# Slice attention as one pipeline over 40 chunks, and a combined product in the Fourier layers

### What is the reference?

```python
# Fourier operator, for each of 4 layers (12 x 12 modes, 32 channels)
x1 = fourier_layer(h, fw[i])                 # rfft2, product by mode, irfft2
x1 = relu(conv1x1(x1, w1_w[i], w1_b[i]))
h = h + conv1x1(x1, w2_w[i], w2_b[i])

# slice attention: B = 8, N = 576 tokens, H = 8 heads, G = 64 slices of 64 features
fx_mid = (x @ W_fx + b_fx).reshape(B, N, H, D).transpose(0, 2, 1, 3)
x_mid = (x @ W_x + b_x).reshape(B, N, H, D).transpose(0, 2, 1, 3)
slice_weights = softmax((x_mid @ W_slice + b_slice) / temp, axis=-1)
slice_norm = slice_weights.sum(axis=2)
slice_token = einsum('bhnc,bhng->bhgc', fx_mid, slice_weights)
slice_token = slice_token / (slice_norm[..., None] + 1e-05)
q, k, v = slice_token @ W_q, slice_token @ W_k, slice_token @ W_v
attn = softmax(einsum('bhgc,bhkc->bhgk', q, k) * SCALE, axis=-1)
out_slice = einsum('bhgk,bhkc->bhgc', attn, v)
out_x = einsum('bhgc,bhng->bhnc', out_slice, slice_weights)
return out_x.transpose(0, 2, 1, 3).reshape(B, N, INNER) @ W_out + b_out
# h = h + this; then the layer norm of the next attention
```

### Which lines change?

Fourier layers: the transposes of the ReLU's output and its 48-column product with the forward cosine and sine table become one product with the identity and the table side by side (176 columns); one tile of the ReLU's output is the stationary operand of both. Its PSUM tile is moved in two parts. The later forward steps take six parts of four instead of four of six. In the last layer the inverse product is done with its operands exchanged, so that it comes out transposed.

Slice stage: one schedule unrolled over 40 chunks and 14 further steps, with the steps of the attention, the output and the norm of earlier batches placed between the chunks. The exponential of a chunk is eight activations, one for each head, from PSUM with the negated maximum as bias and the sum as second result. Pooling has the tokens as stationary operand and 512 columns of slice weights. Products of the weights (W_q with W_k and W_fx, W_v with W_out and W_fx) are made once, ahead. The output is computed transposed for two batches on two halves of the columns and turned back. The norm behind the stage is in the schedule, and the loads of the weights are issued in the stage ahead. Below, removed lines of the slice stage and most of its attention steps are left out.

```diff
...
@@ -158,8 +158,8 @@
 
 
 def fno_steps():
-    steps = [("proj", 1), ("modes", 3), ("mix1", 6), ("inv_x", 6), ("turn_y", 8), ("inv_y", 16), ("turn_r", 16),
-             ("fwd_y", 8), ("turn_x", 6), ("fwd_x", 4), ("mix2", 4)]
+    steps = [("proj", 1), ("modes", 3), ("mix1", 6), ("inv_x", 6), ("turn_y", 8), ("inv_y", 16), ("both", 32),
+             ("turn_x", 6), ("fwd_x", 6), ("mix2", 6)]
     first, owners = {}, []
     for name, n in steps:
...
 
-        fy = sb("fy", [128, 48]); fx = sb("fx", [128, 48]); bx = sb("bx", [128, 128]); by = sb("by", [96, 2, 128])
-        ident = sb("ident", [128, 128])
+        turn_fy = sb("turn_fy", [128, 176]); fx = sb("fx", [128, 48]); bx = sb("bx", [128, 128]); by = sb("by", [96, 2, 128])
+        ident = turn_fy[:, 0:128]; fy = turn_fy[:, 128:176]
...
             for k, src in mine("inv_y", 16):
                 out = relu_u[:, 2 * k:2 * k + 2, :].rearrange("p a n -> p (a n)")
+                if last:
+                    out = r_t[:, k % 8, :].rearrange("p (j g n) -> p g j n", j=2, g=2)
+                    src = src.rearrange("p (g j n) -> p g j n", g=2, j=2)
                 if me == "v":
                     nc.vector.tensor_scalar(out, src, 0.0, None, ALU.max).then_inc(done, 1)
                 else:
                     nc.scalar.activation(out, src, ACT.Relu).then_inc(done, 1)
-            for k, src in mine("turn_r", 16):
-                move(r_t[:, k % 8, :], src).then_inc(done, 1)
             if last:
                 return
-            for k, src in mine("fwd_y", 8):
-                g, x0 = k // 4, 16 * (k % 4)
-                move(g_y[:, g, :, x0:x0 + 16, :].rearrange("p k x c -> p x k c"),
-                     src[:, 0:384].rearrange("p (x k c) -> p x k c", x=16, c=2)).then_inc(done, 1)
+            for x, src in mine("both", 32):
+                new = src[:, 0:352].rearrange("p (g n) -> p g n", g=2)
+                move(r_t[:, x // 2 % 8, 256 * (x % 2):256 * (x % 2) + 256].rearrange("p (g n) -> p g n", g=2), new[:, :, 0:128])
+                move(g_y[:, :, x, :], new[:, :, 128:176]).then_inc(done, 1)
...
                                                 t_x[:, g, 4 * x4:4 * x4 + 4, :, :].rearrange("p x k c -> p (x k c)"), ident[:])
                     i.then_inc(s_full, 1)
 
-                for k in range(16):
-                    emptied(pe, l, FIRST["turn_y"] + k // 2)
-                    out = fill("inv_y", k)
-                    for j in range(2):
-                        i = mm(out[:, 256 * j:256 * j + 256], by[:, j, :], t_y[:, k, :], start=True, stop=True)
-                    i.then_inc(s_full, 1)
                 def project(k):
-                    emptied(pe, l, FIRST["turn_r"] + k)
+                    if last:
+                        emptied(pe, l, FIRST["inv_y"] + k)
+                    else:
+                        for x in (2 * k, 2 * k + 1):
+                            emptied(pe, l, FIRST["both"] + x)
                     at = 128 * (k // 2 % 4)
                     for j in range(4):
                         i = mm(mid[32 * j:32 * j + 32, k // 8, at:at + 128], proj[:, k % 2, :], r_t[:, k % 8, 128 * j:128 * j + 128],
@@ -530,43 +532,49 @@
                     return i
 
                 for k in range(16):
-                    emptied(pe, l, FIRST["inv_y"] + k)
-                    out = fill("turn_r", k)
-                    for j in range(4):
-                        xh, g = 2 * k + j // 2, j % 2
-                        i = nc.tensor.transpose(out[:, 128 * j:128 * j + 128], relu_u[:, xh, 128 * g:128 * g + 128], ident[:])
+                    emptied(pe, l, FIRST["turn_y"] + k // 2)
+                    out = fill("inv_y", k)
+                    for j in range(2):
+                        at = slice(256 * j, 256 * j + 256)
+                        if last:
+                            i = mm(out[:, at], t_y[:, k, 128 * j:128 * j + 128], by[:].rearrange("p j n -> p (j n)"), start=True, stop=True)
+                        else:
+                            i = mm(out[:, at], by[:, j, :], t_y[:, k, :], start=True, stop=True)
                     i.then_inc(s_full, 1)
-                    if k >= 2:
+                    if last and k >= 2:
                         project(k - 2)
+                if not last:
+                    for x in range(32):
+                        emptied(pe, l, FIRST["inv_y"] + x // 2)
+                        out = fill("both", x)
+                        for g in range(2):
+                            i = mm(out[:, 176 * g:176 * g + 176], relu_u[:, x, 128 * g:128 * g + 128], turn_fy[:], start=True, stop=True)
+                        i.then_inc(s_full, 1)
+                        if x % 2 and x >= 5:
+                            project(x // 2 - 2)
                 project(14)
                 project(15).then_inc(s_layer, 1)
...
+            for t, a in sw.loads:
+                sp.dma_start(t, a).then_inc(sw.loaded, 16)
...
+def slice_stage(nc, d, sw, res, xn, xt, ident):
...
+    CHUNKS = 5 * B
+    PAIRS = B // 2
+    H = T // 2
+    W = 5
+    LAG = 2
+    END = CHUNKS + 14
+    RING = 6
+
+    def at(s):
+
+
+        return [(b, s - 5 * b - 7) for b in range(B) if 0 <= s - 5 * b - 7 <= 5]
+
+    def pair_at(s):
+        return [(P, s - 10 * P - 18) for P in range(PAIRS) if 0 <= s - 10 * P - 18 <= 5]
+
+    fills, owner = [], []
+    for s in range(END):
+        if s < CHUNKS:
+            fills.append(("logit", s))
+        for b, r in at(s):
+            fills += {1: [("u", b), ("vo", b)], 2: [("score", b)], 4: [("turn_a", b)], 5: [("ow", b)]}.get(r, [])
+        for P, q in pair_at(s):
+            fills += {0: [("out", P, 0), ("out", P, 1)], 1: [("back", P, 0), ("back", P, 1)], 4: [("xt", 2 * P, 0), ("xt", 2 * P, 1)],
+                      5: [("xt", 2 * P + 1, 0), ("xt", 2 * P + 1, 1)]}.get(q, [])
+        if 0 <= s - LAG < CHUNKS:
+            fills.append(("turn_w", s - LAG))
+    owner = ["v" if f[0] in ("score", "back") else "a" for f in fills]
...
+            def centre(s):
+                _, _, r = chunk(s)
+                k = s % W
+                src = heads(bank_of(("logit", s))[0:r, :])
+                v.wait_ge(*full(("logit", s)))
+                nc.vector.tensor_reduce(mx[0:r, k, :], src, AX, ALU.max).then_inc(s_mx, 1)
+                v.wait_ge(s_mx, s + 1)
+                if s >= W:
+                    v.wait_ge(*emptied(("logit", s - W)))
+                nc.vector.tensor_scalar(nmx[0:r, k, :], mx[0:r, k, :], -1.0, None, ALU.mult).then_inc(s_nmx, 1)
+
+            def divide(s):
+                _, _, r = chunk(s)
+                k = s % W
+                v.wait_ge(*emptied(("logit", s)))
+                nc.vector.reciprocal(rs[0:r, k, :], sm[0:r, k, :]).then_inc(s_rs, 1)
+                v.wait_ge(s_rs, s + 1)
+                nc.vector.tensor_tensor(heads(w[0:r, k, :]), heads(w[0:r, k, :]), rs[0:r, k, :, None].broadcast_to([r, 8, S]), ALU.mult).then_inc(s_prob, 1)
+
+            def slices(b):
+                k = b % 2
+                v.wait_ge(s_pool, 5 * b + 5)
+                nc.vector.tensor_scalar(norm[S:128, :], pool_bank[S:128, k, :], 1e-5, None, ALU.add).then_inc(s_norm, 1)
+                v.wait_ge(s_norm, b + 1)
+                nc.vector.reciprocal(rnorm[S:128, :], norm[S:128, :]).then_inc(s_rnorm, 1)
+                v.wait_ge(s_rnorm, b + 1)
+                nc.vector.tensor_copy(rnorm[0:S, :], rnorm[S:128, :]).then_inc(s_moved, 1)
+                v.wait_ge(s_moved, b + 1)
+                if b >= 2:
+                    v.wait_ge(*full(("score", b - 2)))
+                nc.vector.tensor_tensor(pt[:, k, :], pool_bank[:, k, :], rnorm[:], ALU.mult).then_inc(s_pt, 1)
+
...
...
+            for s in range(END):
+                if s < CHUNKS:
+                    centre(s)
+                for b, r in at(s):
+                    if r == 0:
+                        slices(b)
+                    if r == 2:
+                        att_centre(b)
+                    if r == 3:
+                        att_divide(b)
+                for P, q in pair_at(s):
+                    if q == 1:
+                        added(P)
+                    if q == 2:
+                        variance(P)
+                    if q == 3:
+                        normed(P)
+                if 0 <= s - 1 < CHUNKS:
+                    divide(s - 1)
...
+            for s in range(END):
+                if s < CHUNKS:
+                    _, _, r = chunk(s)
+                    act.wait_ge(s_nmx, s + 1)
+                    if s >= W:
+                        act.wait_ge(s_pool, s - W + 1)
+                    for h in range(8):
+                        at_h = slice(S * h, S * h + S)
+                        i = nc.scalar.activation(w[0:r, s % W, at_h], bank_of(("logit", s))[0:r, at_h], ACT.Exp, bias=nmx[0:r, s % W, h:h + 1], scale=1.0,
+                                                 accum_out=sm[0:r, s % W, h:h + 1])
+                    i.then_inc(s_ea, 1)
...
```

(198 more changed lines are left out.)

347 lines of the change are left out of this document (127 added, 220 removed).

### What does the profiler show before the change?

How to read it: one execution, slowest core, us unless ns; L and a number is a source line. 1 busy time by engine, 2 the same in 40 slices (tenths; PEclk the granted TensorE clock), 3 DMA queues, 4 the chain that set the end, 5 groups by cost and what they waited for, 6 DMA issues and landing times. The chain is left out here.

```text
span 6938.0 us, 216847 instructions
## 1 busy us (share of the span) xinstructions
PE 6540.4 (94%) x88694; PEld 4444.5 (64%) x88694; DVE 5630.6 (81%) x7379; ACT 5173.0 (75%) x4420; POOL 342.0 (5%) x383
## 2 busy tenths in 40 slices
PE   8869999999999999999999999999999687899978
PEld 6746666666666666666666666666666466465546
DVE  3259999999999999999999999999999644455545
ACT  2149998998999899899989998998999311455531
POOL 0011111000000000000000000001000000000000
PEclk8789999999999999999999999999999755899978
DMA  2011110110111011011101110110111000000000
GB/s 64 29 32 36 41 38 25 38 41 25 35 41 38 25 36 43 27 33 40 39 23 36 42 34 27 39 40 25 37 40 36 5 0 0 17 22 21 28 32 7
DMA packets 111399, 215.08 MB, mean 31 GB/s; under 512 B 20163, under 2 KB 32942, under 8 KB 109937
## 3 DMA queue, kind: packets, MB, share of 16 engines
q1 hardware_dynamic: 106606, 188.48, 9.0%
q0 software_dynamic: 576, 9.44, 0.4%
q10 hardware_dynamic: 3278, 3.44, 0.2%
HBM read 175.24 MB, written 21.36 MB: 28 GB/s over the span
## 5 line engine op out<-in xcount | busy, mean ns | idle before, releaser
L1361 PE MATMUL l_score<-l_unit,l_sel 128*32 128x288 f32 x67584 | 4301.2, 408 | 64.2 <-DVE l_unit L1077 37.8
L1208 ACT ACTIVATE l_unit<-l_q,l_xdup 128x2304 f32<-128x2304 f32 x1920 | 4118.1, 2208 | 109.6 <-PE l_score L1361 73.8
L1361 PEld LDWEIGHTS l_score<-l_unit,l_sel 128*32 128x32 f32 x67584 | 2804.2, 109 | 1413.0 <-issue 340.7
L1077 DVE TENSOR_SCALAR l_unit<-l_q,l_xdup 128x2304 f32<-128x2304 f32 x2304 | 3229.7, 1409 | 63.6 <-PE l_score L1361 61.2
L1119 DVE SCALAR_TENSOR_TENSOR l_wide_acc<-l_row,l_minus_k,l_wide_acc 128x576 f32<-128x576 f32 x1512 | 1217.0, 808 | 0.0
L2062 DVE TENSOR_REDUCE mq_mx<-mq_wide 128x1 f32<-128x576 f32 (+1 forms) x320 | 240.4, 751 | 238.8 <-PE mq_wide L2231 238.7
L941 POOL TENSOR_TENSOR l_vbs<-l_vb,l_bvb 128x64 f32<-128x64 f32 x288 | 212.1, 737 | 3654.8 <-PE l_score L1385 3516.2
L1232 ACT ACTIVATE l_e<-l_e,l_vb 128x576 f32<-128x576 f32 x288 | 222.9, 774 | 181.3 <-DVE l_e L1130 166.1
L2152 ACT ACTIVATE mq_p<-mq_wide,mq_nmx 128x576 f32<-128x576 f32 (+1 forms) x320 | 234.0, 736 | 118.6 <-DVE mq_nmx L2064 118.6
L1240 ACT COPY l_at<-l_turn 128x512 f32<-128x512 f32 x288 | 166.8, 579 | 163.6 <-PE l_score L1385 142.4
L1377 PE MATMUL l_acc<-l_e,l_vbs 128*32 128x256 f32 (+1 forms) x2304 | 212.5, 407 | 2.8 <-DVE l_e L1153 2.8
(11 more groups left out here) (351 smaller groups left out, 4555.4 us busy)
## 6 DMA issues: line engine op xcount, KB each, us to landing
l_row<-q_scratch SPq DMA_DIRECT2D x512, 288.0 KB
q_scratch<-l_signed_q SPq DMA_DIRECT2D x72, 144.0 KB, 4.1
fno_w_modes<-in_f_modes POOLq DMA_DIRECT2D x4, 2304.0 KB, 9.4
mq_cr<-ctx_scratch SPq DMA_DIRECT2D x8, 1152.0 KB, 5.4
ctx_scratch<-mq_c_out SPq DMA_DIRECT2D x8, 1024.0 KB, 4.3
fno_lhs<-fno_spec SPq DMA_DIRECT2D x32, 72.0 KB, 2.2
fno_lhs<-fno_spec ACTq DMA_DIRECT2D x32, 72.0 KB, 2.3
ctx_scratch<-mq_c_out SPq DMA_DIRECT2D x8, 128.0 KB, 4.3
```

Of the source, the lines that this page charges most:

```text
L1077: nc.vector.tensor_scalar(unit[:, (KEYS * p + g) % RING, :, :].rearrange("p a t -> p (a t)"), q[:].rearrange("p a t -> p (a t)"), xdup[:, ...
L1208: nc.scalar.activation(unit[:, (KEYS * p + g) % RING, :, :].rearrange("p a t -> p (a t)"), q[:].rearrange("p a t -> p (a t)"), ACT.Relu, b ...
L1361: last = mm(score[32 * j:32 * j + 32, 2 * (p % 3) + half, 0:288], sel[:, j, 15 - g:47 - g], unit[:, (KEYS * p + g) % RING, j, 288 * half:2 ...
```

### What were the times without the change?

| | before |
|---|---|
| device time, median of 3 | 6937.0 us (6929.83 to 6943.42) |
| profiled execution, own time | 6939.7 us |
| its span | 6938.0 us |
| TensorE busy | 6540.4 us (94%) |
| VectorE busy | 5630.6 us (81%) |
| ScalarE busy | 5173.0 us (75%) |
| mean granted TensorE clock | 0.943 |

### What happened to the run time?

Run time went down by 3.1%.

The changed kernel takes 6722.6 us (median of 4, 6717.97 to 6730.11) against 6936.06 us before on the same chip: a ratio of 0.9693 (95% interval 0.9676 to 0.971), 213 us less. Forecast were 6748 us and a range of 6685 to 6835.

A forecast was written before the change was run, and what follows sets the result against it. The prediction took TensorE to bound both stages, mostly at half clock. From 6937 us it took 144 for the slice stage (409 to 265) and 45 for the Fourier layers: 6748 us, 8 in 10 between 6685 and 6835.

The forecast's parts named there:

- The Fourier term: Fourier layers: combined 176-column product with projections 26 us instead of 37; 11 saved in three layers, 9 in the last: 45.
- The step per chunk: Slice stage: 5.3 us for each of 40 overlapped chunks, 212 us; with preparation 13 and drain 40, 265 us.
- surcharge for in-order waits: Slice stage: engine loads near 4 us a chunk, raised to 5.3 us because in-order waits add.
- All three come near 4 us: Slice stage, load per chunk: TensorE 3.7 us at the high clock, ScalarE about 4.1, VectorE about 3.4.
- The strongest way to the other side: TensorE stays at 1.2 GHz, queues wait every step: slice stage 415 us, combined product 15 dearer a layer, 6990; slower 0.03.

### Why was the prediction right?

The forecast was 6748 us, a gain of 189 with 144 in the slice stage and 45 in the Fourier layers; measured were 6722.6 us, a gain of 213. By the profiles, which differ by 218 us, the slice stage gave 21 us more than forecast, the Fourier layers 1 us less, and 10 us came in stages that the forecast left out.

**Main cause: the chunks of the slice stage overlap.** The stage with its norm went from 409 to 244 us, 165 of the 218 us by which the profiles differ. With the overlap alone undone, and every instruction kept, the stage took 415 us: nothing of its gain was left. In its 40 chunks TensorE then stood idle for 160 us, all of it for a chunk's division on VectorE; with the overlap it was idle for 34 us, 12 of them for the division. TensorE's waits in the chunks, without the overlap (first line) and with it (line, what it waited for, us in total, times, longest):

```profile
PE sl_bank L2032 <- DVE sl_w L1774: 159.6, 37, 7.1
...
PE sl_bank L2032 <- DVE sl_w L1774: 12.2, 11, 3.1
PE sl_bank L1997 <- ACT sl_att_t L1868: 11.3, 6, 2.9
PE sl_bank L1973 <- DVE sl_pt L1787: 8.1, 5, 3.7
```

TensorE's granted clock in the 40 chunks was 0.69 without the overlap and 0.88 with it, for the same products. The Trainium skill, page "TensorE: Matmul & The Clock Gate", section "HAM oscillation — how this bites in real kernels", gives advice of this kind, there for waits on DMA transfers: restructure the loop so that TensorE does not wait between its bursts, and the clock stays up. These two runs agree with it.

**The new products share in the gain; how much is open.** The change also does pooling and the output in other products. In the kernel before, pooling took 20.2 us and the output 16.2 us for each pair of batches, without a gap and at a granted clock of 0.50: 146 us for the four pairs. In the changed kernel they take 70 us. The windows of one pair's pooling and one pair's output before, then pooling (two shapes) and output after (busy us and mean ns behind the bar):

```profile
5550.59:5570.77 20.18, 20.18 (x82) 18.28 (x82) 0.77 (x3) 0.37 (x1) 0.00 (x0) 0.50 0.00 1
5870.02:5886.20 16.18, 16.18 (x82) 15.66 (x80) 0.97 (x3) 0.00 (x0) 0.00 (x0) 0.50 0.00 0
...
L2036 PE MATMUL sl_pool<-sl_w,xn 128*128 128x512 f32 x64 | 40.0, 712 | 0.0
...
L2036 PE MATMUL sl_pool<-sl_w,xn 64*128 64x512 f32 x16 | 8.6, 617 | 0.0
...
L2007 PE MATMUL sl_bank<-sl_wt,sl_ow 128*64 128x288 f32 x128 | 21.6, 499 | 0.5 <-ACT sl_ow L1868 0.5
```

So waits were not the only reason for the low clock before. With the overlap undone TensorE was busy for 237 us of the stage instead of the 317 before the change, so the new products save busy time without the overlap too. But its order is stricter than the one before, where each step was done for ten chunks at a time, and TensorE's idle time rose from 93 to 179 us. That 415 us come so near to 409 is chance: these two nearly cancel. The overlap is shown to be worth 171 us with the new products in place; what it would earn with the old products, or the new products in the old order, was not tried.

**The Fourier term was right.** Forecast 45 us, measured 43.9 in the traces; with the old Fourier operator put back the kernel took 6764.1 us, 42 more. The combined product took 27.4 us where 26 were forecast, at a clock of 1.00; 9.6 us saved there and 2.0 in the rest of the layer, where the transposes now run at the high clock, make 11.6 in the second layer. The first three layers lost 37.0 us together, where 33 and a little for the clock were forecast, and the last one 6.4 where 9 were. That the sum came out within about 1 us is partly luck, since the two misses go opposite ways.

**The step per chunk was mis-sized.** The forecast took 5.3 us a chunk, 13 us of preparation and 40 of drain, 265 us; measured were 4.9 us, 10 and 37, 244 us. The step is 15 of these 21 us. The loads of the engines were close: per chunk TensorE 163.3 / 40 = 4.1 us at a clock of 0.88 (forecast 3.7 at the high one, 7 at the low one), ScalarE 3.7 (4.1), VectorE 3.4 (3.4). What was set too high was the surcharge for in-order waits, 1.2 us above the largest load; it is 0.8.

**"All three come near 4 us" hid which ones matter.** By its share of the 197 us for the chunks VectorE is the least busy, 68% against 74% for ScalarE and 83% for TensorE. But 23 us less on VectorE (its reciprocal of the norms replaced by a copy) made the stage 16 us shorter, and the old softmax, with 46 us more on VectorE and 69 us less on ScalarE, made it 32 us longer, while 17.5 us more on ScalarE cost 2.6 us. TensorE answers like VectorE: with pooling done twice, 25 us more of its busy time cost 16. So the exponentials by head, with the sum as second result, earn about 30 us: they move work from an engine that has no slack to the one that has. The timeline of the changed kernel shows how the reciprocal holds up the others (start, time, engine, line):

```profile
5536.97 0.69 DVE L1779 TENSOR_SCALAR sl_norm<-sl_pool 64x512 f32<-64x512 f32 x1
...
5537.70 3.35 DVE L1781 RECIPROCAL sl_rnorm<-sl_norm 64x512 f32<-64x512 f32 x1
...
5541.54 0.69 DVE L1787 TENSOR_TENSOR sl_pt<-sl_pool,sl_rnorm 128x512 f32<-128x512 f32 x1
...
5542.28 1.16 PE L1973 MATMUL sl_bank<-sl_pt,sl_wqk 65*65 65x64 f32 x16 [1.91 <-DVE sl_pt L1787]
...
5543.91 0.31 ACT L1878 ACTIVATE sl_w<-sl_bank,sl_nmx 128x64 f32<-128x64 f32 x1 [3.26 <-DVE sl_nmx L1766]
```

Once per batch 5.2 us of a batch's own work stand in VectorE's queue. The batch's attention products, next in TensorE's program, wait for their result (here 1.91 us), and the next chunk's exponentials wait for the maximum that VectorE takes behind it (3.26 us). In the 40 chunks TensorE waited 8.1 us for these pooled tokens; with the copy in place of the reciprocal it waited 0.8, while its wait for the division did not shrink:

```profile
PE sl_bank L2032 <- DVE sl_w L1774: 13.7, 14, 3.1
...
PE sl_bank L1973 <- DVE sl_pt L1787: 0.8, 1, 0.8
```

The other part of what the 40 chunks gained, 12 us, came as busy time: TensorE's clock in them rose from 0.88 to 0.90.

The Trainium skill, page "Perfetto Trace Analysis", section "Identifying the Most-Contended Engine", goes by the share of busy time for VectorE and ScalarE. By that rule ScalarE would come ahead of VectorE in this loop; the runs say the opposite, and the measurement decides.

**The strongest way to the other side.** The forecast named queues that wait on one another at every step, 9 us a chunk and a stage of 415 us, with TensorE at 1.2 GHz. That is nearly what the kernel without overlap did, at 9.1 us a chunk and 415 us, though at a clock of 0.69, between the two levels. In the change itself TensorE was granted 0.88 in the loop, so it did not come about. The total that the forecast gave for this case, 6990 us, does not follow from its terms: 150 us more in the slice stage and three times 15 in the Fourier layers make 6943 of 6748.

What stays open: how the slice stage's gain divides between the overlap and the new products, and some 8 us of the difference in the two last stages, whose code is unchanged.

### What carries over to other kernels?

In a stage whose engines take turns, price the chain of one tile from hand to hand (here 9 us) and the largest load of one engine (here 4 us): overlap moves the time from the first toward the second, and here TensorE's clock rose with it. When the change also alters the work, try each alone: a run that undoes one of them does not price the other. Then find the engines with no slack by adding or removing work on each, not by their busy share: a long instruction in the queue of an engine that is idle a third of the time can still hold up the next product in TensorE's order. Work moved from such an engine can pay even if the receiver takes longer over it: here 46 us off VectorE and 69 us onto ScalarE made the stage 32 us shorter.

### What did the runs show of the hardware that was not expected?

- VectorE's reciprocal of 64 x 512 values took 3.35 us, where a scalar addition of that shape took 0.69 and a copy 0.42. The Trainium skill, page "VectorE: DVE Perf Modes", section "First, the fixed hardware budget", says that the reciprocal is an iterated divide; the trace agrees in that it takes eight times as long as the copy.
- Eight exponentials of 64 columns, each with an accumulator read, started 0.29 us apart, though the two instructions show as 0.31 and 0.20 us: they overlap, so a chunk's eight take 2.3 us.

```profile
5567.09 0.31 ACT L1878 ACTIVATE sl_w<-sl_bank,sl_nmx 128x64 f32<-128x64 f32 x1
5567.29 0.20 ACT L1878 ACTIVATION_READ_ACCUMULATOR sl_w<-sl_bank,sl_nmx 128x1 f32 x1
...
5567.38 0.31 ACT L1878 ACTIVATE sl_w<-sl_bank,sl_nmx 128x64 f32<-128x64 f32 x1
```

- In the Fourier layer before, TensorE was busy 21.65 of 22.29 us with 48-column products and was granted 0.65; with 176-column products, busy 27.37 of 27.40 us, it was granted 1.00. In the slice stage before, 20.18 us of pooling products without a gap were granted 0.50. A busy share near 100% did not go with the high clock there.
